# Routing inverted by a scatter to memory instead of one-hot products, value products in quarters, last transfer in 8 KB rows

### What is the reference?

```python
x = x + xattn(layernorm(x), ctx)          # 16 heads, scores 64 x 64 per head and batch
logits = layernorm(x) @ router_w.T + expert_bias
scores = softmax(logits)
top_w, top_idx = top_k(scores, 4)
top_w = top_w / sum(top_w)
g, u = h @ gate_proj[e], h @ up_proj[e]   # h: the second layernorm, 256 -> 224
out = sum over the 4 experts of top_w * ((silu(g) * u) @ down_proj[e])
x = x + out
```

### Which lines change?

`rank_rows`, `invert` and their tiles are gone. For each tile, VectorE forms the place of its four choices (expert * 1024 + rank), and GpSimd writes the token number to each place in an array `slots` in memory, by four indirect transfers of 128 numbers. The array is filled with zeros first and is loaded back once all 32 have arrived. The value product uses four 64x64 quarters of keys per tile without the block-diagonal copy (`BD`), for both batches at once, after both are transposed. The scores read the keys in place. The router's transposition moves behind the scores, its logits into the middle of the projection. The loops over tiles are unrolled on TensorE, VectorE, ScalarE and GpSimd. The last transfer uses rows of 8 KB.

```diff
@@ SyncE
+            sp.wait_ge(casts, 1)
+            sp.dma_start(slots.rearrange("(c s) a -> c (s a)", s=P), EMPTY[:, :]).then_inc(emptied, 16)
...
+            sp.wait_ge(place_sent, 16 * TOPK * T)
+            sp.dma_start(INVT, slots.rearrange("(c s) a -> c (s a)", s=P)).then_inc(slots_loaded, 16)
@@ GpSimd
-            def step(i):
-                rows_twice(i)
-                rstd2(i - 1)
-                keys(i + 1)
...
+            def place(t):
+                gp.wait_ge(emptied, 16)
+                gp.wait_ge(place_done, t + 1)
+                for k in range(TOPK):
+                    gp.indirect_dma_start(out=slots, out_offset=bass.IndirectOffsetOnAxis(ap=PLACE[:, t, k:k + 1], axis=0),
+                                          in_=TOK[:, t:t + 1], in_offset=None).then_inc(place_sent, 16)
+
+            for t in range(T):
+                rstd2(t)
+                if t >= 2:
+                    place(t - 2)
+            place(T - 2)
+            place(T - 1)
...
-                gp.dma_start(out.rearrange("(t p) i -> p t i", p=P), odd.rearrange("(t p) i -> p t i", p=P),
-                             accum_op=ALU.add).then_inc(merged, 16)
+                gp.dma_start(out.rearrange("(p t) i -> p (t i)", p=P), odd.rearrange("(p t) i -> p (t i)", p=P),
+                             accum_op=ALU.add, max_dma_last_dim=8 * D * 4).then_inc(merged, 16)
@@ ScalarE, step
                 pt(i, 0)
                 queries(i + 1, 0)
-                latent(i, 0)
                 pt(i, 1)
                 queries(i + 1, 1)
+                latent(i, 0)
                 latent(i, 1)
@@ VectorE, rank(t)
                 dve.tensor_reduce(RK4[:, :], OR[:, :, :], AX.X, ALU.add).then_inc(rk, 1)
                 dve.wait_ge(rk, r + 3)
-                dve.tensor_copy(RI4[:, :], RK4[:, :]).then_inc(rk, 1)
-                dve.wait_ge(rk, r + 4)
-                dve.tensor_scalar(J4[:, :], RI4[:, :], 7, None, ALU.arith_shift_right).then_inc(rk, 1)
-                dve.tensor_scalar(S4I[:, :], RI4[:, :], P - 1, None, ALU.bitwise_and).then_inc(rk, 1)
-                dve.wait_ge(rk, r + 6)
-                dve.tensor_copy(S4F[:, :], S4I[:, :]).then_inc(rk, 1)
-                dve.scalar_tensor_tensor(EJ4[:, :], I4F[:, :], float(T), J4[:, :], ALU.mult, ALU.add).then_inc(ej_done, 1)
+                dve.scalar_tensor_tensor(PLACE[:, t, :], I4F[:, :], float(T * P), RK4[:, :], ALU.mult,
+                                         ALU.add).then_inc(place_done, 1)
+                dve.sem_inc(rk, 1)
@@ TensorE
-            def attend(t, b):
...
-                pe.matmul(bank[4 + b][:, :], BD[:, b, :], PT[:, b, :], start=True, stop=True).then_inc(ctx_done, 1)
+            def attend(t):
...
+                for b in range(2):
+                    for lo in (0, 64):
+                        to = lo if b == 0 else 64 - lo
+                        m = pe.matmul(bank[4 + b][to:to + 64, :],
+                                      KR[lo:lo + 64, 2 * t + b, :],
+                                      PT[lo:lo + 64, b, :], start=True, stop=True)
+                m.then_inc(ctx_done, 2)
...
-                route(i - 2)
                 for q in range(NP):
                     score(i, q)
-                logits(i - 2)
+                route(i - 2)
...
-                for q in range(NP):
+                for q in range(NP // 2):
+                    project(i - 1, q)
+                logits(i - 2)
+                for q in range(NP // 2, NP):
                     project(i - 1, q)
                 ranks(i - 2)
-                invert(i - 3)
                 transposed(i, 0)
                 for q in range(4):
                     query(i + 1, 0, q)
-                attend(i, 0)
                 transposed(i, 1)
                 for q in range(4):
                     query(i + 1, 1, q)
-                attend(i, 1)
+                attend(i)
...
+            pe.wait_ge(slots_loaded, 16)
                 pe.matmul(bank[5][:, 0:NT], INVT[:, :], OHCT[:, 0:NT], start=True, stop=True).then_inc(tab_done, 1)
```

More of the change, by code:

```diff
@@ L65, in build @@
         KVT = sb("KVT", [P, B, L])
-        BD = sb("BD", [P, 2, P])
         QREG = sb("QREG", [P, H * CQ])
@@ L84, in build @@
         GQ = QREG[:, 0:NP * P].rearrange("p (q n) -> p q n", q=NP)
-        KVS = QREG[:, NP * P:NP * P + 2 * L].rearrange("p (b l) -> p b l", b=2)
         PR = WORK[:, 0:1024].rearrange("p (b q l) -> p b q l", b=2, q=NP)
@@ L117, in build @@
         MT = sb("MT", [P, E], F16)
-        IOTAH = sb("IOTAH", [P, P], F16)
         TRI = sb("TRI", [P, P], F16)
@@ L123, in build @@
         RK4 = sb("RK4", [P, TOPK])
[L124 to L131, removed]
+        PLACE = sb("PLACE", [P, T, TOPK], U32)
+        TOK = sb("TOK", [P, T])
+        EMPTY = sb("EMPTY", [P, P])
         CMP = sb("CMP", [P, E, T])
@@ L173, in build @@
         pt_done, pt_evac = sem("pt_done"), sem("pt_evac")
-        bd_ready, keys_ready = sem("bd_ready"), sem("keys_ready")
         ctx_done, ctx_evac = sem("ctx_done"), sem("ctx_evac")
@@ L178, in build @@
         xt2_done, xt2_evac = sem("xt2_done"), sem("xt2_evac")
-        ej_done, tok_done, rk_read = sem("ej_done"), sem("tok_done"), sem("rk_read")
+        place_done, place_sent, rk_read = sem("place_done"), sem("place_sent"), sem("rk_read")
+        emptied, slots_loaded = sem("emptied"), sem("slots_loaded")
         lg_done, lg_read, rt = sem("lg_done"), sem("lg_read"), sem("router_step")
@@ L182, in build @@
         casts, mt_done, rk_done, rk = sem("casts"), sem("mt_done"), sem("rk_done"), sem("rank_step")
-        ohs_done, inv_done, tb, tab_done, tab_ready = sem("ohs_done"), sem("inv_done"), sem("table_step"), sem("tab_done"), sem("tab_ready")
+        tb, tab_done, tab_ready = sem("table_step"), sem("tab_done"), sem("tab_ready")
         slots_ready, row_stored, weight_stored = sem("slots_ready"), sem("row_stored"), sem("weight_stored")
@@ L194, in build @@
         odd = nc.dram_tensor("odd", (B * S, D), F32, kind="Internal").ap()
+        slots = nc.dram_tensor("slots", (E * T * P, 1), F32, kind="Internal").ap()
         def nth_gather(q, j):
@@ L289, in _ @@
             gp.wait_ge(ropc, 1)
[L291 to L308, removed]
             def rstd2(t):
@@ L460, in exp @@
                 for q in range(NP):
-                    act.activation(PR[:, b, q, :], bank[2 + b][:, q * L:(q + 1) * L], ACT.Exp, bias=NM[:, b, q:q + 1],
-                                   accum_out=SM[:, b, q:q + 1]).then_inc(exp_done, 1)
+                    to = q if b == 0 else q ^ 1
+                    act.activation(PR[:, b, to, :], bank[2 + b][:, q * L:(q + 1) * L], ACT.Exp, bias=NM[:, b, q:q + 1],
+                                   accum_out=SM[:, b, to:to + 1]).then_inc(exp_done, 1)
             def pt(t, b):
@@ L468, in pt @@
                 if positive(t):
-                    act.wait_ge(ctx_done, 2 * t + b - 1)
+                    act.wait_ge(ctx_done, 2 * t)
                 evac(PT[:, b, :], bank[2 + b][:, :]).then_inc(pt_evac, 1)
@@ L474, in latent @@
                     return
-                act.wait_ge(ctx_done, 2 * t + b + 1)
+                act.wait_ge(ctx_done, 2 * t + 2)
                 if positive(t):
@@ L510, in _ @@
             queries(0, 1)
[L511 to L515, removed]
+            for i in range(T + 2):
                 step(i)
@@ L718, in tally @@
                     return
-                r = 7 * t
+                r = 4 * t
                 if positive(t):
@@ L725, in tally, with rank @@
                 dve.tensor_tensor(RUN[:, :], bank[5][:, E:2 * E], RUN[:, :], ALU.add).then_inc(rk_read, 1)
-            def rank_split(t):
-                r = 7 * t
+            def rank(t):
+                if no_tile(t):
+                    return
+                r = 4 * t
                 dve.tensor_tensor(OR[:, :, :], OH[:, :, :], RK[:, :].unsqueeze(1).to_broadcast([P, TOPK, E]),
@@ L775, in step @@
                 tally(i - 2)
-            dve.tensor_copy(IOTAH[:, :], CN[:, C_IOTA:C_IOTA + P]).then_inc(casts, 1)
+            dve.memset(EMPTY[:, :], 0.0).then_inc(casts, 1)
             dve.tensor_copy(TRI[:, :], CN[:, C_TRI:C_TRI + P]).then_inc(casts, 1)
@@ L782, in _ @@
             dve.memset(SLOT[:, :, 1], NOWHERE).then_inc(casts, 1)
-            dve.tensor_scalar(TOK[:, :], GCOL, 1.0, None, ALU.add).then_inc(casts, 1)
+            dve.tensor_scalar(TOK[:, :], STEP, GCOL, 1.0, ALU.add, ALU.add).then_inc(casts, 1)
             dve.wait_ge(casts, 7)
             dve.wait_ge(ld["router"], 32)
-            dve.sem_inc(inv_done, 1)
-            for i in range(3):
+            for i in range(T):
                 step(i, first=(i == 0))
-            with dve.Fori(3, T - 1) as i:
-                step(i)
-            step(T - 1)
             rank(T - 3)
@@ L801, in _ @@
             tally(T - 1)
-            rank_split(T - 1)
+            rank(T - 1)
             dve.wait_ge(rk_read, T)
@@ L808, in _ @@
```

(43 more changed lines are left out.)

### What did one profiled run look like?

One profiled execution on the slowest core, in us unless ns is written; L12 is line 12 of the kernel. 1 busy time (PEld: TensorE's weight loads), 2 busy tenths in 40 slices (PEclk: granted clock), 3 DMA queues, 4 the chain that ended last, 5 costly groups with the idle time before them and its releaser, 6 DMA issues.

```text
span 305.5 us, 7614 instructions
## 1 busy us (share of the span) xinstructions
PE 250.1 (82%) x2019; PEld 177.8 (58%) x2020; DVE 135.8 (44%) x505; ACT 125.9 (41%) x513; POOL 126.6 (41%) x117
## 2 busy tenths in 40 slices
PE   8578989999999999661798989989899999998000
PEld 6577768888888888351545645555555555555000
DVE  0642425388878888878413223323232322323000
ACT  1524557577586776600053323323333333322000
POOL 1241001110210210000255778778778778877420
PEclk9979999999999999996599999999999999999755
DMA  7999999920110100100032443554354444455362
GB/s 272 385 421 424 460 365 242 254 98 3 38 35 2 35 17 21 35 17 18 13 90 48 73 77 72 78 87 68 61 82 76 68 71 84 67 86 81 45 96 41
DMA packets 16483, 35.18 MB, mean 115 GB/s; under 512 B 4256, under 2 KB 12448, under 8 KB 15968
## 3 DMA queue, kind: packets, MB, share of 16 engines
q0 software_dynamic: 8672, 11.10, 22.0%
q1 hardware_dynamic: 6928, 21.33, 19.8%
q10 hardware_dynamic: 864, 2.50, 2.2%
HBM read 27.51 MB, written 9.37 MB: 121 GB/s over the span
## 4 chain that ended last, share of the span: by engine, by line
PE 59%; DMA 20%; DVE 7%; ACT 4%; issue 4%; POOL 1%; SPq 1%; DVEq 0%; POOLq 0%; ACTq 0%
PE bank L1179 14%; DMA XN<-rows,IDX 13%; PE bank L996 9%; PE bank L1203 7%; PE bank L1054 6%; PE bank L1045 5%; DMA WORK<-kcqp_b 4%; PE bank L1168 3%; ACT WORK L461 3%; PE bank L1021 3%; PE bank L1031 3%; PE bank L1192 2%; DVE WORK L878 1%; PE bank L940 1%; DMA out<-WORK,IDX 1%
## 5 line engine op out<-in xcount | busy, mean ns | idle before, releaser
L1179 PE MATMUL bank<-WGU,XN 128*128 x156 | 67.8, 557 | 0.0
L353 POOL DMA_INDIRECT XN<-rows,IDX x39 | 38.5, 988 | 13.5 <-issue 8.2
L461 ACT ACTIVATE WORK<-bank,NM 128x64 f32<-128x64 f32 x128 | 38.3, 348 | 10.4 <-DVE NM L626 10.4
L1203 PE MATMUL bank<-STAGE,CA 112*128 x156 | 40.0, 380 | 0.0
L1179 PEld LDWEIGHTS bank<-WGU,XN 128*128 128x128 f32 x156 | 26.4, 189 | 17.6 <-issue 14.5
L362 POOL DMA_INDIRECT out<-WORK,IDX x20 | 31.8, 1590 | 11.1 <-issue 5.7
L868 DVE TENSOR_TENSOR WORK<-WORK,bank 128x224 f32<-128x224 f32 x39 | 15.1, 388 | 45.7 <-ACT WORK L549 45.7
L362 POOL DMA_INDIRECT odd<-WORK,IDX x19 | 30.1, 1586 | 8.5 <-issue 7.3
L398 ACT ACTIVATE XN<-bank 128x256 f32<-128x256 f32 x40 | 15.3, 383 | 41.4 <-PE bank L1168 41.4
L996 PE MATMUL bank<-XNT,M 128*128 128x128 f32 (+1 forms) x256 | 31.1, 275 | 0.9 <-issue 0.9
L549 ACT ACTIVATE WORK<-bank 128x224 f32<-128x224 f32 x39 | 13.9, 357 | 43.3 <-PE bank L1179 43.3
(11 more groups left out here) (136 smaller groups left out, 359.3 us busy)
## 6 DMA issues: line engine op xcount, KB each, us to landing
WGU<-wgu SPq DMA_DIRECT2D x1, 7168.0 KB, 34.4
STAGE<-wd SPq DMA_DIRECT2D x1, 3584.0 KB, 22.8
STAGE<-wq SPq DMA_DIRECT2D x4, 512.0 KB, 15.5
STAGE<-woT SPq DMA_DIRECT2D x2, 1024.0 KB, 20.6
WORK<-kcqT_a SPq DMA_DIRECT2D x2, 512.0 KB, 8.9
X<-x ACTq DMA_DIRECT2D x2, 512.0 KB, 8.4
odd<-ZERO SPq DMA_DIRECT2D x1, 1024.0 KB, 25.0
out<-X SPq DMA_DIRECT2D x8, 128.0 KB, 1.7
```

The costliest lines, as they stand in the source:

```text
L353: gp.indirect_dma_start(out=XG[:, k, :], out_offset=None, in_=rows, in_offset=bass.IndirectOffsetOnAxis(ap=rows_of, axis=0)).then_inc(gath ...
L461: act.activation(PR[:, b, q, :], bank[2 + b][:, q * L:(q + 1) * L], ACT.Exp, bias=NM[:, b, q:q + 1], accum_out=SM[:, b, q:q + 1]).then_inc ...
L1179: last = pe.matmul(bank[2 + j % 2][:, 0:2 * F], XGT[:, j % 2, c, :], WGU[:, bass.ds(e, 1), c, :].rearrange("p a f -> p (a f)"), start=(c = ...
L1203: last = pe.matmul(bank[6 + j % 2][:, 0:D], ACT_T[:, j % 2, c, :], WD[:, bass.ds(e, 1), c, :].rearrange("p a f -> p (a f)"), start=(c == 0 ...
```

### How long did it take before?

| what | value |
|---|---|
| time, median of 3 runs (lowest to highest) | 308.76 us (306.73 to 309.1) |
| the profiled execution: its own time, its span | 307.64 us, 305.5 us |
| mean granted TensorE clock, share of full speed | 0.941 |
| busy: TensorE, VectorE, ScalarE, GpSimd | 82%, 44%, 41%, 41% |
| one tile of the attention loop, start to start of the same product | 12.15 us (100.19 to 112.34) |
| inversion products of one tile on TensorE (L1101) in the chain | 0.24 us |
| router work of one tile on VectorE, L672 to L687 | 1.6 us (130.83 to 132.45) |
| one-hots of one tile on VectorE, L749 to L760 | 1.8 us (138.15 to 139.96) |
| scatters and gathers of the expert stage on GpSimd (L353, L362) | 100.4 us busy |
| last transfer: GpSimd starts to issue it | 290.45 us |

### What was predicted before the run?

The prediction took TensorE to bound the attention loop, at 12.15 us per tile. It summed 308.8 - 1.5 (loop) + 6.5 (seam) - 4.5 (last transfer) = 309.3, forecasting 309.5 us, range 303.5 to 314.

### What happened to the run time?

Change in run time: +4.2%.

The changed kernel takes 323.49 us (median of 4 runs, 320.03 to 326.1) against 308.93 us of the kernel before in the same comparison: ratio 1.0417, 95% interval 1.0367 to 1.0468, so 12.9 us more (0.0417 x 308.93). It is slower, and outside the range of the prediction (303.5 to 314 us). Two of its four executions ran at a lower granted clock, the profiled one among them (325.06 us, span 323.2 us); the ratio leaves them out (the two medians as they stand are 14.6 us apart), and of the profile only differences are read that other kernels repeat.

The account below looks back on a forecast made before the run.

Parts of the forecast that it names:

- the scatters touch nothing but the seam: Attention loop and seam to the experts: scatters were charged only at the seam, plus 6.5 us, with no cost inside the loop.
- the term of 2 us for landing: Seam to the experts: after issuing ends near 151.5, the scatters land in 2 us, before 2 us for the reload.
- The issuing at the seam: Behind the last rstd on GpSimd: 12 issues 1.26 us apart end 15 us later; slot numbers at 156.5 instead of 149.9.
- Value products in quarters, router work later: Attention loop: new value product 1.0 us, gain 1.0 us per tile, mostly turned into a wait from the third step; 1.5 us in all.
- 8 KB rows in the last transfer: Last transfer, 10.8 us with 1 KB rows: 6 to 7 us estimated, minus 4.5 us, or 0 if accumulation sets the rate.
- its own rivals: Whole kernel: 315 us if wide rows and loop gain nothing (slower by over 1%: 0.31); 303 if loop keeps 1.0 per tile (faster: 0.27).

### Why was the prediction wrong?

The main cause of the measured 12.9 us is the scatter of token numbers: with the scatter taken out and the one-hot products put back, the rest of the change took 307.33 us (ratio 0.9898, 3.2 us below the kernel before), so the scatter costs 16.1 us. About half of that is GpSimd's issuing and the reload at the seam to the experts, about half that choices of one expert lie 4 bytes apart in memory. With the same 4-byte writes placed 64 bytes apart, the kernel took 315.25 us (ratio 1.0213, 6.6 us above the kernel before, so 6.3 us below the changed one), although its reload is 2.6 us longer (4.75 against 2.17 us). By ratios the change falls into three parts: everything but the scatter -3.2 us; the scatter with quickly landing writes +7.2 us (6.6 - 2.6 + 3.2); the packed places +8.9 us (12.9 - 6.6 + 2.6). They add up to 12.9 us by the way they are formed. Each ratio is good to about 2 us, so which of the last two is larger is not shown.

- **The step that failed: that the scatters touch nothing but the seam, and there the term of 2 us for landing.** The prediction put the 20 scatters that are issued inside the loop at nothing, without a reason. In the changed kernel two steps of the loop took 12.91 and 19.78 us instead of 12.1, 8.5 us more in all. At the seam it counted 2 us of landing behind the end of the issuing; measured were 5.9 us (6.85 from the start of the last issue). With places 64 bytes apart no step of tiles 1 to 6 was over 11.87 us, and landing took 1.2 us from the end of the issuing (2.14 from its start). The size of the write is not it (4 and 64 bytes landed alike at that distance), nor the small stretch of memory (packed places with the experts spread over 1 MB: landing 12.06 us, 327.96 us).
- **It is not the unrolled code.** The kernel with unrolled loops and no scatter has steps of 11.8 to 11.9 us; the kernel before with rolled loops on TensorE, VectorE and ScalarE and scatters alone has one of 24.11 us and took 339.83 us.
- **The issuing at the seam was predicted well.** The prediction set twelve issues behind the last rstd, 1.26 us apart, and the slot numbers 20.6 us after it, 6.5 us later than before (its own terms add up to 21.0 us). With spaced places they were written 23.3 us after it, 20.7 without the longer reload; before it was 14.0. In the changed kernel, with its slow landing, the seam grew by 11.2 us. Putting four of the twelve issues ahead of the rstd, with 64-byte places, took 4.3 us off by the ratios (316.13 to 311.28 us) and 3.6 us off the seam: GpSimd's issuing holds the seam there.
- **Value products in quarters, router work later: the mechanism was right, and the end of the loop was missed.** The prediction had 1.0 us for the new product and 1.5 us from the loop, as the normalization would wait behind the later router work. From its start to the start of the next product, the product fell from 1.76 us per tile to 0.91. An early step without router work gained 0.7 us (11.04 against 11.77, start to start of the value product). Over the whole loop up to the last tile the step fell by only 0.27 us (11.80 against 12.07): TensorE now waits about 0.6 us per tile for the normalization, which stands behind the router work on VectorE. That this order is the cause is read from the traces; no run put the router work back alone. What the prediction left out is the last tile, where TensorE stands for 1.5 and 0.9 us before its value product: its step took 13.36 us instead of 10.81 in the kernel with the one-hots restored, more than the whole gain of the steps before it (first to last rstd 84.18 us against 83.25). The granted clock fell to 0.50 there, while the kernel before kept 1.00. It is not rare: of seven profiled kernels with the new order six have a last step of 13.10 to 14.22 us, and only one, with 64 bytes per choice, kept the clock and took 11.02.
- **8 KB rows in the last transfer: right in direction, mis-sized.** 4.5 us were taken, 2.8 us measured from issue to landing (10.8 to 8.0 us), 2.9 us from the start of the issue to the end of the span, 0.7 us of it in issuing (1.64 to 0.93 us on GpSimd). Eight times fewer rows removed a quarter of the time.
- **The range was too narrow by its own rivals.** The prediction gave 303.5 to 314 us and named 303 and 315 us as ways in which it could end. The measured time lies outside either way.

The Trainium skill, page "DMA: Bandwidth & Descriptors", section "Specifications", says that transfers below 512 bytes make the DMA engines read, modify and write. Here it does not tell the cases apart: writes of 4 and of 64 bytes both lie below 512 and landed in 2.1 us when each had its own 64 bytes, and 4-byte writes took 6.85 to 12.06 us when they were packed. By its size rule alone all these kernels would have been alike.

What stays open is how slow writes stop TensorE. In the profile its idle time then has no releaser that is shown, the DMA engines look nearly idle (share 0.01 from 94 to 96 us, 0.00 from 96 to 100), and ScalarE and SyncE are late in the same moment. That the long steps come and go with the packed places is shown; the way from one to the other is not. It is irregular, too: in the changed kernel five tiles' scatters are issued inside the loop and only the first two meet a long step, while with the scatters ahead of the rstd steps 3 and 6 are long (23.76 and 16.02 us).

The traces hold one clue. Transfers of 16 KB on a queue marked "instruction" run all through the loop, and in the stretch where packed places are written they are slower. From 70 to 90 us (queue and kind, packets, MB, share of the 16 engines' time), in the changed kernel and in the one with 4 bytes 64 apart:

```profile
q8 instruction: 2, 0.03, 1.2%
q8 instruction: 2, 0.03, 0.7%
```

That is 1.9 us for each against 1.1. An engine that waits for its instructions would idle without a releaser, in rolled and in unrolled code. But no such transfer is recorded from 88 to 104 us, where TensorE stands, and no run tested it, so this is a guess. How far apart places must lie was not measured between 4 and 64 bytes.

### What carries over to other kernels?

A scatter into memory is priced in three parts: the issuing on GpSimd (1.26 us per transfer of 128 numbers here, in series behind whatever the queue holds), the landing, and what it does to everyone else meanwhile. Give each scattered number its own 64 bytes, even at sixteen times the array: the time fell by 6.3 us in a kernel of 309 us (8.9 us gained, 2.6 us paid for the longer reload). Before small work of a tile is moved off VectorE and TensorE to GpSimd, look at what the last tile will wait for: the one-hots cost VectorE 1.8 us per tile, and the loop's step was 11.8 us with them and, with spaced scatters, without them; the scatters stood on the critical path for over 15 us behind the last tile.

### What did the runs show of the hardware that was not expected?

- 4-byte writes from scatters that fall next to each other land 3 to 6 times more slowly than the same writes 64 bytes apart (6.85 to 12.06 us against 2.14), in a 64 KB array and in one of 1 MB.
- Around them, TensorE, ScalarE and SyncE can stand for several microseconds with no releaser in the trace (in one place ScalarE 7.86 us, TensorE 4.38 us, and an issue on SyncE 4.01 us instead of 0.33), in rolled and in unrolled code.
- In the stretch where they are written, 16 KB transfers on the queue marked "instruction" took 1.9 us each instead of 1.1 (70 to 90 us of the span).
- Such a halt also costs clock: the granted clock went to 0.50 (1.2 GHz) after it, and the instructions behind it took up to twice as long (in the kernel before with scatters alone 2.08 against 1.02 us for the same two instructions of the value product).
- Four 64x64 quarters of a product overlap: eight instructions of 512 columns took 1.09 us where two of the same length, undivided, took 1.02 us.
